# One transformer block in float32: the same instructions in another order on all engines, with three of them moved and 12 zero products in place of 20

## What was changed

Each engine's list gets another order; the arithmetic and the number of real products, reductions, exponentials and transfers stay. Beside the order:

- the copy of the last two transposed tiles of normed rows to SBUF (step 7) goes from VectorE to ScalarE;
- the offset additions of step 0's second half and of step 1 go from VectorE to GpSimd; one of step 7 goes from GpSimd to VectorE;
- one half of step 0's rotation of q goes from GpSimd to VectorE and one half of step 7's from VectorE to GpSimd, the norm of step 7's first half from VectorE to GpSimd; three sets of the key transfers change queue between SyncE and ScalarE;
- three zero products are added at new places and eleven go: 12 in place of 20;
- the places where the tables of ScalarE's functions are loaded ahead change, and so does how often the list alternates between exponentials and gelus;
- a constant tile is twice as wide, and one wait on the sums is written as a loop that waits for the same counts.

The diff, cut to its core (the rest is of the same kind, for the middle steps):

```diff
@@ -304,35 +305,37 @@
             sp.dma_start(w2_sb[:, :, :], w2.rearrange("(c p) n -> p c n", p=P)).then_inc(s_mlp_w, LANDED)
             for m in range(4, STEPS):
                 load_x(m)
+            place_v(0, 0, 2)
             place_k(0, 0, 0, 2)
...
             place_k(0, 0, 2, 4)
-            place_v(0, 0, 2)
             place_v(0, 2, 4)
-            place_k(1, 0)
+            place_k(1, 1)
             place_v(1)
-            place_k(2, 1)
+            place_v(2)
             place_k(2, 0)
-            place_v(2)
+            place_k(3, 1)
+            place_k(3, 0)
             place_v(3)
-            place_k(3, 0)
-            place_k(3, 1)
             place_k(4, 1)
+            place_v(4)
             store(0, 0, 2)
-            store(0, 2, 4)
-            place_v(4)
+            place_k(5, 0)
+            place_k(5, 1)
             place_v(5)
-            place_k(5, 1)
-            place_k(5, 0)
             place_k(6, 0)
             place_k(6, 1)
             place_v(6)
+            store(0, 2, 4)
+            store(1)
+            place_k(7, 1, 0, 2)
             place_k(7, 0, 0, 2)
-            place_k(7, 1, 0, 2)
+            place_k(7, 0, 2, 4)
             place_k(7, 1, 2, 4)
-            place_k(7, 0, 2, 4)
             place_v(7, 0, 2)
+            store(2)
+            store(3)
             place_v(7, 2, 4)
-            for m in range(1, 7):
+            for m in range(4, 7):
                 store(m)
             store(7, 0, 2)
             store(7, 2, 4)
...
@@ -529,98 +526,97 @@
             zero_k_dve(1, 1)
             x_statistics(0, 0, 2)
             x_aggregate(0, 0, 2)
+            zero_k_dve(0, 0)
             x_statistics(0, 2, 4)
-            zero_k_dve(0, 0)
             x_aggregate(0, 2, 4)
             copy_modulation()
             modulate(0, 0, 2)
             dve.wait_ge(s_mod, 2)
             add_offset_dve(0, 0, 2)
             normalise_dve(0, 2, 4)
+            cosine_products(0, 0)
+            modulate(0, 2, 4)
             swap_partners(0, 0)
-            modulate(0, 2, 4)
-            add_offset_dve(0, 2, 4)
-            cosine_products(0, 0)
             rotate_dve(0, 1, 0, 2)
-            swap_partners(0, 1)
+            rotate_dve(0, 0, 0, 2)
             modulate(1)
             cosine_products(0, 1)
-            add_offset_dve(1)
+            swap_partners(0, 1)
             rotate_dve(0, 1, 2, 4)
-            rotate_dve(0, 0, 0, 2)
-            modulate(2)
+            rotate_dve(0, 0, 2, 4)
             swap_partners(1, 0)
             cosine_products(1, 0)
+            cosine_products(1, 1)
+            swap_partners(1, 1)
             shift(0, 0)
-            swap_partners(1, 1)
-            cosine_products(1, 1)
+            modulate(2)
+            shift(0, 1)
             transpose_exp(0, 0)
-            shift(0, 1)
+            modulate(3)
+            transpose_exp(0, 1)
             divide(0, 0)
-            modulate(3)
             transpose_y(0, 0, 2)
-            transpose_exp(0, 1)
+            shift(1, 1)
             residual(0, 0, 2)
+            divide(0, 1)
             norm_statistics(0, 0, 2)
+            transpose_y(0, 2, 4)
             norm_aggregate(0, 0, 2)
-            divide(0, 1)
             shift(1, 0)
             cosine_products(2, 0)
             swap_partners(2, 0)
-            shift(1, 1)
-            transpose_y(0, 2, 4)
+            transpose_exp(1, 0)
             cosine_products(2, 1)
             swap_partners(2, 1)
             transpose_exp(1, 1)
-            transpose_exp(1, 0)
             residual(0, 2, 4)
+            divide(1, 0)
             divide(1, 1)
-            divide(1, 0)
             norm_statistics(0, 2, 4)
+            norm_aggregate(0, 2, 4)
             modulate(4)
-            norm_aggregate(0, 2, 4)
             transpose_y(1)
+            cosine_products(3, 0)
             swap_partners(3, 0)
-            cosine_products(3, 0)
             swap_partners(3, 1)
             cosine_products(3, 1)
             shift(2, 1)
+            mlp_residual(0, 0, 2)
+            shift(2, 0)
             residual(1)
-            shift(2, 0)
...
@@ -649,21 +644,20 @@
             divide(6, 1)
             divide(6, 0)
             transpose_y(6)
-            transpose_exp(7, 0)
             residual(6)
             shift(7, 1)
+            transpose_exp(7, 0)
+            transpose_exp(7, 1)
             divide(7, 0)
+            divide(7, 1)
             transpose_y(7, 0, 2)
+            transpose_y(7, 2, 4)
             residual(7, 0, 2)
             norm_statistics(7, 0, 2)
             norm_aggregate(7, 0, 2)
-            transpose_exp(7, 1)
-            divide(7, 1)
-            transpose_y(7, 2, 4)
             residual(7, 2, 4)
             norm_statistics(7, 2, 4)
             norm_aggregate(7, 2, 4)
-            evict_nT_dve(7, 2, 4)
             mlp_residual(7, 0, 2)
             mlp_residual(7, 2, 4)
 
...
@@ -800,66 +796,68 @@
             normalise_pool(0, 0, 2)
             x_inv_sigma(0, 2, 4)
             x_inv_sigma_sums(1)
+            pool.wait_ge(s_mod, 2)
+            add_offset(0, 2, 4)
             x_inv_sigma_sums(2)
+            add_offset(1)
             normalise_pool(2)
-            zero_v(1)
-            rotate(0, 0, 2, 4)
             x_inv_sigma_sums(3)
             rotate(1, 1)
             normalise_pool(3)
-            pool.wait_ge(s_mod, 2)
             add_offset(2)
             rotate(1, 0)
+            x_inv_sigma_sums(4)
+            zero_v(1)
             add_offset(3)
             mlp_inv_sigma(0, 0, 2)
             mlp_normalise(0, 0, 2)
-            x_inv_sigma_sums(4)
+            x_inv_sigma_sums(5)
             rotate(2, 1)
-            x_inv_sigma_sums(5)
             rotate(2, 0)
             mlp_inv_sigma(0, 2, 4)
             mlp_normalise(0, 2, 4)
             rotate(3, 1)
+            add_offset(4)
             x_inv_sigma_sums(6)
-            add_offset(4)
             rotate(3, 0)
-            normalise_pool(6)
             mlp_inv_sigma_sums(1)
             mlp_normalise(1)
+            add_offset(5)
+            x_inv_sigma_sums(7, 0, 2)
             rotate(4, 1)
-            add_offset(5)
+            normalise_pool(6)
             rotate(4, 0)
-            x_inv_sigma_sums(7, 0, 2)
-            add_offset(6)
+            normalise_pool(7, 0, 2)
             mlp_inv_sigma_sums(2)
             mlp_normalise(2)
+            x_inv_sigma_sums(7, 2, 4)
             rotate(5, 1)
-            x_inv_sigma_sums(7, 2, 4)
             normalise_pool(7, 2, 4)
+            add_offset(6)
             rotate(5, 0)
             mlp_inv_sigma_sums(3)
+            add_offset(7, 2, 4)
             mlp_normalise(3)
-            add_offset(7, 0, 2)
...
@@ -956,62 +953,63 @@
             act.dma_start(wsc_sb[:, :], w_scale).then_inc(s_mod_w, LANDED)
             act.dma_start(wof_sb[:, :], w_offset).then_inc(s_mod_w, LANDED)
             act.wait_ge(s_const, 3)
+            load_table(ACT.Exp, 0)
             zero_v_act(0)
-            load_table(ACT.Exp, 0)
             x_sums(1)
             x_sums(2)
             evict_v(0, 0, 2)
             normalise(1)
             place_k_act(0, 1, 0, 2)
-            evict_v(0, 2, 4)
             x_sums(3)
             place_k_act(0, 1, 2, 4)
+            evict_v(0, 2, 4)
+            x_sums(4)
             exponentiate(0, 0)
+            place_k_act(1, 0)
+            exponentiate(0, 1)
+            scale_w1_act()
+            evict_v(1)
+            x_sums(6)
             x_sums(7, 0, 2)
-            evict_v(1)
-            place_k_act(1, 1)
-            exponentiate(0, 1)
             x_sums(5)
-            x_sums(4)
-            scale_w1_act()
+            evict_v(2)
+            normalise(4)
+            exponentiate(1, 0)
+            evict_nT(0, 0, 2)
+            exponentiate(1, 1)
+            evict_v(3)
             x_sums(7, 2, 4)
-            evict_nT(0, 0, 2)
-            exponentiate(1, 0)
-            evict_v(2)
-            exponentiate(1, 1)
             gelus(0, 0, 0, 2)
+            place_k_act(2, 1)
             gelus(0, 1, 0, 2)
             gelus(0, 2, 0, 2)
-            normalise(4)
-            evict_v(3)
+            gelus(0, 3, 0, 2)
+            evict_nT(0, 2, 4)
             load_table(ACT.Gelu_apprx_tanh, 1)
-            gelus(0, 3, 0, 2)
-            x_sums(6)
-            evict_nT(0, 2, 4)
...
             gelus(5, 1)
             gelus(5, 2)
             gelus(5, 3)
-            exponentiate(7, 1)
             evict_nT(6)
-            load_table(ACT.Gelu_apprx_tanh, 5)
             gelus(6, 0)
             take_mlp_out(5)
             gelus(6, 1)
             gelus(6, 2)
             gelus(6, 3)
             evict_nT(7, 0, 2)
+            take_mlp_out(6)
             gelus(7, 0, 0, 2)
-            take_mlp_out(6)
             gelus(7, 1, 0, 2)
             gelus(7, 2, 0, 2)
+            evict_nT(7, 2, 4)
             gelus(7, 3, 0, 2)
             gelus(7, 0, 2, 4)
             gelus(7, 1, 2, 4)
...
```

(227 more changed lines are left out.)

8 lines of the change are left out of this document (3 added, 5 removed).

## The program it belongs to

```python
b, l, d = x.shape                       # 128, 32, 128
scale = t_emb @ w_scale
offset = t_emb @ w_offset
h = layer_norm(x) * scale + offset
q = h @ wq / jnp.sqrt(jnp.asarray(d, h.dtype))
q = q.reshape(b, l, NH, KD).transpose(0, 2, 1, 3)      # NH = 16, KD = 8
k = (h @ wk).reshape(b, l, NH, KD).transpose(0, 2, 1, 3)
v = (h @ wv).reshape(b, l, NH, KD).transpose(0, 2, 1, 3)
q = rotary_pos_emb(q)
k = rotary_pos_emb(k)
a = jax.nn.softmax(jnp.einsum('bhik,bhjk->bhij', q, k), axis=-1)
y = jnp.einsum('bhij,bhjv->bhiv', a, v)
y = y.transpose(0, 2, 1, 3).reshape(b, l, d)
x = x + y @ wo
h2 = layer_norm(x, mlp_ln_scale)
h2 = jax.nn.gelu(h2 @ w1) @ w2          # 128 -> 512 -> 128
return x + h2
```

## Where the time went without the edit

| what | value |
|---|---|
| median of 3 runs | 153.61 us (153.49 to 153.76) |
| the profiled execution's own time | 153.22 us |
| its span in the profile | 151.4 us |
| TensorE busy | 139.2 us, 92% of the span |
| VectorE busy | 121.0 us, 80% |
| ScalarE busy | 108.8 us, 72% |
| GpSimd busy | 106.9 us, 71% |
| share of TensorE in the chain that ended last | 68% |
| TensorE's granted clock | full in all 40 slices |

### Its profile

How to read it: one execution, slowest core, us unless ns; L and a number is a source line. 1 busy time by engine, 2 the same in 40 slices (tenths; PEclk the granted TensorE clock), 3 DMA queues, 4 the chain that set the end, 5 groups by cost and what they waited for, 6 DMA issues and landing times.

```text
span 151.4 us, 5751 instructions
## 1 busy us (share of the span) xinstructions
PE 139.2 (92%) x2148; PEld 101.9 (67%) x2148; DVE 121.0 (80%) x210; ACT 108.8 (72%) x327; POOL 106.9 (71%) x186
## 2 busy tenths in 40 slices
PE   6988689797988969999999999999999999999992
PEld 5765366544865846767686668676777885949991
DVE  6879989999999899999899678979999974443021
ACT  4893706797893999628989948985599768973530
POOL 8878979988849898768698789893688008613800
PEclk9999999999999999999999999999999999999999
DMA  5897122320014310015230100013011127020231
GB/s 129 260 280 194 40 52 64 93 51 0 26 48 108 80 46 4 0 39 143 49 77 13 56 9 4 28 48 78 17 26 30 35 52 210 6 69 4 69 104 37
DMA packets 17788, 10.14 MB, mean 67 GB/s; under 512 B 2528, under 2 KB 16864, under 8 KB 17760
## 3 DMA queue, kind: packets, MB, share of 16 engines
q1 hardware_dynamic: 16816, 9.18, 22.8%
q10 hardware_dynamic: 944, 0.59, 1.6%
HBM read 3.21 MB, written 2.10 MB: 35 GB/s over the span
## 4 chain that ended last, share of the span: by engine, by line
PE 68%; DVE 12%; issue 7%; POOL 5%; ACT 5%; DVEq 0%; POOLq 0%; ACTq 0%
PE bank_o L1171 19%; PE bank_s L1161 17%; PE bank_s L1123 9%; PE bank_qk L1100 7%; PE bank_qk L1141 6%; PE bank_t L1148 4%; DVE neg_max L418 4%; DVE eT L428 3%; POOL k_spread L676 2%; PE bank_t L1155 2%; PE bank_t L1092 2%; POOL xn L684 2%; PE bank_o L1110 2%; ACT xn L874 2%; DVE shifted L421 2%
## 5 line engine op out<-in xcount | busy, mean ns | idle before, releaser
L1171 PEld LDWEIGHTS bank_o<-w_sb,gelu 128*128 128x128 f32 x256 | 31.0, 191 | 3.8 <-issue 3.0
L1171 PE MATMUL bank_o<-w_sb,gelu 128*128 128x128 f32 x256 | 33.5, 279 | 0.0
L1161 PE MATMUL bank_s<-nT,w1s_sb 128*128 128x512 f32 (+1 forms) x80 | 31.7, 515 | 0.8 <-ACT nT L946 0.8
L952 ACT ACTIVATE gelu<-bank_s 128x512 f32<-128x512 f32 (+1 forms) x40 | 19.2, 511 | 8.9 <-PE bank_s L1161 7.1
L940 ACT ACTIVATE expd<-shifted 128x1024 f32<-128x1024 f32 x16 | 16.9, 1056 | 8.8 <-DVE shifted L421 8.6
L760 POOL TENSOR_TENSOR sin_qk<-swap_qk,rope_sb 128x512 f32<-128x512 f32 (+1 forms) x16 | 18.3, 1141 | 6.1 <-issue 5.1
L428 DVE STREAM_TRANSPOSE eT<-expd 128x1024 f32<-128x1024 f32 x16 | 19.5, 1226 | 2.3 <-ACT expd L940 2.3
L418 DVE TENSOR_REDUCE neg_max<-bank_s 128x32 f32<-128x1024 f32 x16 | 19.5, 1217 | 1.9 <-PE bank_s L1123 1.6
L421 DVE TENSOR_TENSOR shifted<-bank_s,neg_max 128x1024 f32<-128x1024 f32 x16 | 19.6, 1225 | 1.5
L1161 PEld LDWEIGHTS bank_s<-nT,w1s_sb 128*128 128x128 f32 x80 | 13.5, 190 | 7.5 <-issue 6.8
L1123 PE MATMUL bank_s<-k_spread,qT 64*32 64x256 f32 x512 | 16.9, 381 | 0.6 <-DMA k_spread<-kT 0.6
(11 more groups left out here) (88 smaller groups left out, 269.4 us busy)
## 6 DMA issues: line engine op xcount, KB each, us to landing
x_sb<-x_in SPq DMA_DIRECT2D x7, 256.0 KB, 4.9
v_diag<-v_pad SPq DMA_DIRECT2D x24, 72.0 KB, 2.2
block_out<-x_sb SPq DMA_DIRECT2D x6, 256.0 KB
k_spread<-kT SPq DMA_DIRECT2D x40, 32.0 KB, 1.9
v_diag<-v_pad SPq DMA_DIRECT2D x16, 36.0 KB, 2.6
w_sb<-w_in SPq DMA_DIRECT2D x2, 256.0 KB, 3.9
block_out<-x_sb SPq DMA_DIRECT2D x4, 128.0 KB
k_spread<-kT SPq DMA_DIRECT2D x24, 16.0 KB, 1.8
```

Source lines behind the costliest of these rows:

```text
L952: nc.scalar.activation(gelu[m % 2][:, c, cols(lo, hi)], bank_s[:, c, cols(lo, hi)], ACT.Gelu_apprx_tanh).then_inc(b_g, hi - lo)
L1161: nc.tensor.matmul(bank_s[:, c, cols(lo, hi)], w1s_sb[:, P * c:P * (c + 1)], nT[:, cols(lo, hi)], start=True, stop=True).then_inc(b_h, hi ...
L1171: last = nc.tensor.matmul(bank_o[:, DIM * t:DIM * (t + 1)], gelu[m % 2][:, c, P * t:P * (t + 1)], w2_sb[:, c, :], start=(c == 0 and t == l ...
```

## On the chip

Run time went up by 1.8%.

The changed kernel takes 156.14 us (155.56 to 157.22, 4 runs) against 153.55 us for the kernel before in the same comparison: a ratio of 1.0175, 95% interval 1.0118 to 1.0233. It is slower by about 2.7 us. The profiled execution took 156.0 us, with a span of 154.0 us.

A forecast was written before the change was run, and what follows sets the result against it. VectorE was taken to bound the kernel up to 60 us, TensorE from then on. Gains of 0.36 us (less VectorE work) and 0.7 us (order) made about 1.1 us, from 153.6 to 152.5 us, range 150.8 to 154.1.

The forecast's parts named there:

- VectorE sets the pace up to 60 us, TensorE from then on, so only what TensorE loses before 60 us counts: Whole kernel: VectorE busy 9.90 of 10.00 us from 20 to 30 us; TensorE full from 60 us nearly to the end.
- Eight zero products fewer are worth almost nothing: TensorE: worth 4.0 us at 0.50 us each, but nearly all stand where it would wait; almost no gain counted.
- The wait of 1.1 us for the residual between 50 and 60 us shrinks by 0.7 us, and VectorE has 0.36 us less to do: Before 60 us: earlier residual and second-layer products fill TensorE's gap, 0.7 us; two additions less, one half rotation more, 0.36 us.
- The rival, GpSimd late with additions and normed rows, 154.6 us: Before 60 us: late GpSimd rows and rotations stall VectorE and TensorE about 1 us; chance of any slower time 0.24.
- The last copy on ScalarE counts for nothing: Last copy moved to ScalarE: lies under other products, so nothing was counted for it.

## Review

### Why the prediction was wrong

The prediction gave 152.5 us, about 1.1 us faster; the kernel takes 156.14 us, 1.75% slower (1.18 to 2.33%). The main cause is that TensorE's program comes in blocks of 256 instructions and two of them came too late: TensorE stood still 1.59 and 1.69 us from one product to the next inside runs of small products that hold no wait. The step that failed is that the end moves only by what TensorE loses before 60 us to waits or to zero products: these pauses are neither, and one of them lies at 87 us. The sum had no term for them.

With only instructions that do nothing added, in places where TensorE waits anyway, both pauses went and the loss fell to 0.29% (interval -0.04 to 0.62%), at 154.25 us. With zero products in most of their places, so that the clock stayed full too, it was -0.19% (-0.49 to 0.11%), at 153.38 us. Of the 2.7 us, about 2.2 us (1.75 less 0.29%) went with the pauses; the fillers and the full clock took off another 0.7 us (0.29 to -0.19%). By the medians it is 1.9 and 0.9 us. But the kernel without pauses was mostly at half speed for 6.8 us, the changed kernel for 3.4 us. Runs with the same 3.4 us can be compared: three of the changed kernel (155.56 to 156.28 us, median 156.00) and three of the 12 without pauses (153.25 to 153.84 us, median 153.73). They put 2.3 us to the pauses. The other nine runs without pauses, at 6.8 us, had a median of 154.44 us, 0.7 us more. With three runs a side, of which only one has a trace, this split is an estimate.

How the pauses come about is read from places and packets. The page lists 17 packets of instructions of 16 KB each for TensorE's 4,423 instructions. The first product behind each pause stands 200 instructions past a multiple of 256 in TensorE's program (968 and 2504 in the changed kernel; 1992 in the kernel before when eight zero products were taken out of it, which gave it a pause of 2.51 us in an order otherwise untouched). With 64 do-nothing waits at the head of TensorE's list, which move everything behind them by 32 instructions, both pauses of the changed kernel were gone. A packet of instructions ends 1.28 to 1.44 us ahead of the first product behind each pause.

The run of products that weighs a step's values is 256 instructions and takes about 1.5 us when it doesn't stop, so a block whose packet starts just ahead of it or inside it is late. Such a run on an edge is not enough: in the kernel before, six edges lie in runs of this kind without a stop, one of them also at instruction 968, where the packet had ended 7.45 us earlier. With the 64 waits the edges 968 and 2504 lie in the same two runs as in the changed kernel, with packets that had ended 8.25 and 3.04 us earlier. What differs is when the packet starts: 1.09 and 0.56 us before TensorE's last product ahead of the edge in the changed kernel, 8.39 and 4.41 us before it at the same two edges in the kernel before. The two packets then took 1.24 and 0.96 us, and those of all runs 0.88 to 1.67 us, so they started late and were not slow. The change altered the number of instructions (32 fewer by the eight zero products alone) and their order, and with both the time at which each block came and the place in the lists at which it was needed.

Of the Trainium skill, the page "Runtime: NRT & Kernel Launch", section "Instruction fetch mechanics", states that programs stream in blocks of 16 KiB, 256 instructions, with the next fetched while one runs; the trace agrees, with 17 packets of 16 KB. It calls the fetch hidden by the pace at which instructions are issued; here the measurement differs, with 1.59 and 1.69 us in the open.

Point by point:

- **VectorE sets the pace up to 60 us, TensorE from then on, so only what TensorE loses before 60 us counts: wrong.** The second pause lies at 87 us, where TensorE has no other idle time, and from there on it is full to 140 us, so the pause goes into the end. The first, at 42 us, counts because VectorE waited 1.44 us behind it. The new order also idles TensorE 0.51 us from 60 to 70 us and 0.66 us from 70 to 80 us, where it idled 0.04 us and nothing before.
- **Eight zero products fewer are worth almost nothing: wrong.** TensorE's busy time fell by 3.9 us, and that was no gain, as forecast. But TensorE was busy for only 2.41 us from 20 to 26 us (5.62 before), and its granted clock fell to half, 1.2 GHz, from 25.6 to 29.1 us. Eight zero products put into TensorE's waits kept the clock at full and made the kernel 0.9 us faster than do-nothing waits in those places did (154.25 to 153.38 us), against a stretch of 6.8 us at half speed. And taken out of the kernel before, with its order untouched, eight such products left a pause of 2.51 us behind and made it 2.1% slower (1.2 to 3.0%, from two runs at 155.18 and 157.41 us).
- **The wait of 1.1 us for the residual between 50 and 60 us shrinks by 0.7 us, and VectorE has 0.36 us less to do: seen, but not a gain.** The wait was gone and TensorE idled 0.57 us there instead of 1.65; VectorE's busy time fell from 121.0 to 118.8 us over the whole run. It was paid for earlier: with clock and pauses mended, TensorE still idles 3.18 us from 20 to 30 us, where it idled 1.52 us before. With both mended, the whole order is level with the old one (0.19% faster, interval -0.49 to 0.11%), where 1.1 us was forecast.
- **The rival, GpSimd late with additions and normed rows, 154.6 us: the waits came, the price didn't.** TensorE waited 2.1 us for GpSimd's additions and 2.9 us for its normed rows in the changed kernel (0.4 and 1.7 us before), mostly where VectorE sets the pace. With the list of GpSimd unchanged, and only zero products and waits put into TensorE's, the kernel was level with the one before, and these waits were 1.0 and 0.5 us.
- **The last copy on ScalarE counts for nothing: nothing speaks against it.** It ran from 145.8 to 146.2 us, and TensorE had no wait from 90 us to its last product at 151 us. It was not tried alone.

What stays open: why a block's packet starts at once behind one edge and 5.7 us behind another. For the kernel before without eight zero products I had named three places of late blocks, and one of them paused.

### What to carry to other kernels

When an order of thousands of instructions on TensorE is changed, look for idle time put down to "issue" inside a run that holds no wait, and count where it begins in the compiled program; if the places agree modulo the block and a packet of instructions ends shortly ahead of each, move the program by a few instructions, in a stretch where the engine waits anyway, before judging the order. Products whose results nobody reads can have two uses at once, keeping the clock and keeping the place, so taking them out is no free saving even where they stand under a wait. Put a filler or a shift inside a wait: 64 do-nothing waits at the head of the list delayed the first product by 3.0 us, and the time stayed at 156.07 us though both pauses were gone.

### What the runs showed of the hardware

- A late block of TensorE's program shows as a pause of 1.4 to 2.3 us put down to "issue". In the eight traces, with 16 edges each, the first product past an edge came no sooner than 1.27 us after the end of the block's packet; in the kernel before the shortest was 3.01 us.
- 64 `wait_ge` calls at the head of TensorE's list became 32 instructions and put off the first product by 2.98 us; 32 calls became 15 and put it off by 1.24 us. The 17 instructions between took 1.74 us, 102 ns each.
- A pause of 2.5 us in the middle of the kernel, at 71 to 74 us, was followed by a stretch at half speed (0.50 from 74 to 77 us), so a late block may cost twice. After the pauses of 1.59 and 1.69 us in the changed kernel the clock stayed full.
